# Layer borders with products issued ahead, and a ternary layer in bf16 parts

### Which function is being tuned?

```python
def _L1_ffn_ref(...):                       # gated: Hadamard-turned weights
    x = jax.nn.silu(x_gate) * x_up          # 256 -> 1024
    ...                                     # 1024 -> 256
def _L2_attn_ref(...):
    u = jnp.einsum('bld,rd->blr', x, Wu) + bu
    v = jnp.einsum('bld,rd->blr', x, Wv) + bv
    h = jax.nn.relu(jnp.einsum('bld,hd->blh', x, Wg1) + bg1)
    gates = jax.nn.sigmoid(jnp.einsum('blh,rh->blr', h, Wg2) + bg2)
    global_out = jnp.cumsum(u * gates, axis=1) * (v * gates)
    return t_out + jnp.einsum('blr,rd->bld', global_out, Wu.T[:R, :])   # t_out: depthwise conv, width 3
def _L2_ffn_ref(x, W_fc, W_proj):
    w1 = _ternary_weight(W_fc, GROUP)       # w + (q * scale in bf16 - w), q in {-1, 0, 1}
    h = jnp.square(jax.nn.relu(jnp.einsum('bsd,hd->bsh', x, w1)))
    return jnp.einsum('bsh,dh->bsd', _rms_norm(h), _ternary_weight(W_proj, GROUP))
def _L3_ffn_ref(...):
    h = jax.nn.silu(g) * u                  # dequantised weights
    return jnp.einsum('bsi,hi->bsh', h, Wd)
```

### What does the change do?

Six things are done.

- glu_pe no longer goes through chunks_pe: it waits for the residual sum right ahead of the down products, not ahead of the up products of the next chunk. l2_pe and l2f_pe do the same.
- During and behind the four down turns of layer 1's last chunk, TensorE makes layer 2's products for chunk 0 and the first ones of chunk 1; ScalarE and VectorE have their counterparts there. The buffers of layer 2 are set (and so its weights loaded) after the first tail of layer 1's gated part.
- The first four up turns of the ternary part stand ahead of the last tail's turns of layer 2.
- In the ternary part the up products are bf16: the weight is q * scale in bf16 alone, x is split into three bf16 parts (high and middle by ScalarE, residuals by VectorE, beginning inside layer 2), and three products take the place of one in f32. The steps of the ternary weight that subtracted and added w for the first matrix are gone.
- There the up turns of chunk c+1 alternate with half down turns of chunk c; ScalarE squares the hidden rows and GpSimd only adds; mean and root of a chunk are taken in the middle of the next chunk's turns.
- In the last gated part the first two up turns stand ahead of the last tail's turns of layer 3's attention.

```diff
-def glu_pe(k, pe, a, s, down_ready, between=None):
+def glu_pe(k, pe, a, s, between=None, early=0, front=None):
...
+    up(0, early)
+    for c in range(NC):
         if c + 1 < NC:
             up(c + 1)
         else:
             pe.wait_ge(a.h_s, HT * NC)
+        pe.wait_ge(k.r_done, NC * s + c)
         for j in range(TPC):
             for it in range(HT):
                 last = pe.matmul(f_tile(k, j), a.h[:, c % 2, it, P * j:P * (j + 1)], a.down[:, it, :],
                                  start=it == 0, stop=it == HT - 1)
-        return last
...
+            if j == TPC - 1:
+                last.then_inc(k.f_ready, 1)
+            if front and c == NC - 1:
+                front(j)
+        if c >= 1:
+            tail_pe(k, pe, NC * (s + 1) + c - 1, c - 1)
+    if front:
+        front(TPC)
+    tail_pe(k, pe, NC * (s + 2) - 1, NC - 1)
...
 def glu_dve(...):
     for c in range(NC):
         if c + 1 < NC:
             hidden(c + 1)
-        tail_dve(k, dve, st, NC * s + c, c)
+        elif front:
+            front(0)
+        tail_sum(k, dve, NC * s + c, c)
+        tail_stats(k, dve, st, NC * s + c)
+        if front and c == NC - 1:
+            front(1)
+        tail_norm(k, dve, NC * s + c, c)
...
 def l1f_pool(k, pool, st):
     for c in range(NC):
         tail_pool(k, pool, st, 3 * NC + c)
+        if c == 0:
+            l2_set(k, pool)
...
+def l2_early_pe(k, pe, j):
+    if j == 0:
+        pe.wait_ge(k.l2.ld, 16 * 10)
+        pe.wait_ge(k.l1f.h_s, HT * NC)
+        l2_hidden_pe(k, pe, 0)
+    if j == 1:
+        l2_gates_pe(k, pe, 0, 0)
+    if j == 2:
+        l2_gates_pe(k, pe, 0, 1)
+    if j == TPC:
+        l2_hidden_pe(k, pe, 1)
+        l2_gates_pe(k, pe, 1, 0)
...
+def l2_early_act(k, act, i):
+    if i == 0:
+        act.wait_ge(k.l2.ld, 16 * 10)
+        l2_hidden_act(k, act, 0)
+        l2_gate_act(k, act, 0, 0)
+        l2_gate_act(k, act, 0, 1)
+    if i == 1:
+        l2_hidden_act(k, act, 1)
+        l2_gate_act(k, act, 1, 0)
...
+def l2_early_dve(k, dve, st, i):
+    if i == 0:
+        dve.wait_ge(k.l2.ld, 16 * 10)
+        l2_conv(k, dve, st, 0)
+        for r in range(KT):
+            l2_sums(k, dve, st, 0, r)
+            l2_gated(k, dve, 0, r)
+    if i == 1:
+        l2_sums(k, dve, st, 1, 0)
...
 def l2_dve(k, dve, st):
+    l2_gated(k, dve, 1, 0)
+    l2_sums(k, dve, st, 1, 1)
+    l2_gated(k, dve, 1, 1)
+    l2_conv(k, dve, st, 1)
     for c in range(NC):
...
+        tail_sum(k, dve, NC * 4 + c, c)
+        tail_stats(k, dve, st, NC * 4 + c)
+        if c == NC - 1:
+            l2f_hidden(k, dve, 0)
+        tail_norm(k, dve, NC * 4 + c, c)
+        dve.wait_ge(k.xn_done, NC * 4 + c + 1)
+        if c >= 2:
+            x_low(k, dve, c - 2)
+        if c >= 1:
+            x_residual(k, dve, c - 1)
...
 def l2_pe(k, pe):
...
+    pe.wait_ge(k.l2f.part, len(TERNARY_DVE))
+    for it in range(EARLY2):
+        l2f_up(k, pe, 0, it)
+    tail_pe(k, pe, NC * 6 - 1, NC - 1)
+EARLY2 = 4
...
+def x_high(k, act, c):
+    act.activation(a.XP[:, c, 0, :, :], k.XT[:, :, CH * c:CH * (c + 1)], ACT.Copy).then_inc(a.x_cast, 1)
+def x_middle(k, act, c):
+    act.wait_ge(a.x_res, c + 1)
+    act.activation(a.XP[:, c, 1, :, :], a.xr, ACT.Copy).then_inc(a.x_cast, 1)
+def x_residual(k, dve, c):
+    dve.wait_ge(a.x_cast, X_HIGH[c])
+    if c >= 1:
+        dve.wait_ge(a.x_low, c)
+    dve.tensor_tensor(a.xr, k.XT[:, :, CH * c:CH * (c + 1)], a.XP[:, c, 0, :, :], ALU.subtract).then_inc(a.x_res, 1)
+def x_low(k, dve, c):
+    dve.wait_ge(a.x_cast, X_MIDDLE[c])
+    dve.wait_ge(a.x_res, c + 1)
+    dve.tensor_tensor(a.XP[:, c, 2, :, :], a.xr, a.XP[:, c, 1, :, :], ALU.subtract).then_inc(a.x_low, 1)
+def l2f_up(k, pe, c, it):
+    n = HT * c + it
+    if it == 0:
+        pe.wait_ge(a.x_low, c + 1)
+    if n >= 2:
+        pe.wait_ge(a.r_s, n - 1)
+    for kt in range(KT):
+        for part in range(3):
+            last = pe.matmul(k.PS[:, n % 2, :], a.up[:, kt, P * it:P * (it + 1)], a.XP[:, c, part, kt, :],
+                             start=(kt, part) == (0, 0), stop=(kt, part) == (KT - 1, 2))
+    last.then_inc(a.mm, 1)
...
 def l2f_pe(k, pe):
...
+    for it in range(EARLY2, HT):
+        up(0, it)
+    for c in range(NC):
+        if c + 1 < NC:
+            up(c + 1, 0)
+            up(c + 1, 1)
+        pe.wait_ge(a.h_s, HT * (c + 1))
+        pe.wait_ge(k.r_done, NC * 5 + c)
+        for d in range(2 * TPC):
+            if d == TPC:
+                squares(c)
+            down(c, d // 2, d % 2)
+            if c + 1 < NC and d + 2 < HT:
+                up(c + 1, d + 2)
+        if c >= 1:
+            tail_pe(k, pe, NC * 6 + c - 1, c - 1)
+    tail_pe(k, pe, NC * 7 - 1, NC - 1)
...
 def l2f_act(k, act, st):
...
+            if it >= 1:
+                square(c, it - 1)
...
 def l2f_pool(k, pool, st):
     def squares(c):
...
-                st.link(pool.tensor_tensor(a.sq, h, h, ALU.mult))
-                st.link(pool.tensor_tensor(acc, acc, a.sq, ALU.add))
...
+            pool.tensor_tensor(acc, acc, a.sq[:, it % 2, :], ALU.add).then_inc(a.add_s, 1)
+            if it == 5 and c >= 1:
+                root(c - 1)
...
 def l3_pe(k, pe):
...
+    pe.wait_ge(k.l3f.w, L3F_PIECES + 4)
+    for it in range(EARLY3):
+        glu_up(k, pe, k.l3f, 7, 0, it)
     tail_pe(k, pe, NC * 8 - 1, NC - 1)
+EARLY3 = 2
```

More of the change, by code:

```diff
@@ L1397, in glu_alloc, with glu_up, up @@
     a.sil_s, a.h_s = s(name + "_silu"), s(name + "_hidden")
-def glu_pe(k, pe, a, s, down_ready, between=None):
+def glu_up(k, pe, a, s, c, it):
     PS = k.PS
-    def up(c):
+    n = HT * c + it
+    if it == 0:
         pe.wait_ge(k.xt_done, NC * (s - 1) + c + 1)
[L1405 to L1418, removed]
+    if n >= 2:
+        pe.wait_ge(a.sil_s, n - 1)
+    for kt in range(KT):
+        last = pe.matmul(PS[:, n % 2, :], a.gate[:, kt, P * it:P * (it + 1)], k.XT[:, kt, CH * c:CH * (c + 1)],
+                         start=kt == 0, stop=kt == KT - 1)
+    last.then_inc(a.g_mm, 1)
+    if n >= 2:
+        pe.wait_ge(a.h_s, n - 1)
+    for kt in range(KT):
+        last = pe.matmul(PS[:, 2 + n % 2, :], a.up[:, kt, P * it:P * (it + 1)], k.XT[:, kt, CH * c:CH * (c + 1)],
+                         start=kt == 0, stop=kt == KT - 1)
+    last.then_inc(a.u_mm, 1)
+def glu_pe(k, pe, a, s, between=None, early=0, front=None):
+    def up(c, first=0):
+        for it in range(first, HT):
+            glu_up(k, pe, a, s, c, it)
             if between:
                 between(c, it)
-    def main(c):
+    up(0, early)
+    for c in range(NC):
         if c + 1 < NC:
@@ L1453, in glu_act, with glu_dve @@
     for c in (NC - 2, NC - 1):
+        if front:
+            front(c - NC + 2)
         tail_act(k, act, NC * (s + 1) + c, c)
-def glu_dve(k, dve, st, a, s, up_scale=None, between=None):
+def glu_dve(k, dve, st, a, s, up_scale=None, between=None, front=None):
     def hidden(c):
@@ L1663, in l2_sp @@
         sp.dma_start(dst, src).then_inc(a.ld, 16)
-def l2_pe(k, pe):
[L1667 to L1697, removed]
@@ new lines, in l2_hidden_pe, with l2_gates_pe @@
+def l2_hidden_pe(k, pe, c):
+    a, PS = k.l2, k.PS
+    pe.wait_ge(k.xt_done, NC * 3 + c + 1)
+    if c >= 1:
+        pe.wait_ge(a.hs_s, c)
+    for kt in range(KT):
+        last = pe.matmul(PS[0:64, 0, :], a.wg1[:, kt, :], k.XT[:, kt, CH * c:CH * (c + 1)], start=kt == 0, stop=kt == KT - 1)
+    last.then_inc(a.hmm, 1)
+def l2_gates_pe(k, pe, c, r):
+    a, PS = k.l2, k.PS
+    X = lambda kt: k.XT[:, kt, CH * c:CH * (c + 1)]
+    n = KT * c + r
+    if n >= 1:
+        pe.wait_ge(a.u_s, n)
+    for kt in range(KT):
+        last = pe.matmul(PS[:, 2, :], a.wu[:, kt, P * r:P * (r + 1)], X(kt), start=kt == 0, stop=kt == KT - 1)
+    last.then_inc(a.umm, 1)
+    pe.wait_ge(a.hs_s, c + 1)
+    if n >= 1:
+        pe.wait_ge(a.g_s, n)
+    pe.matmul(PS[:, 1, :], a.wg2[:, P * r:P * (r + 1)], a.hs, start=True, stop=True).then_inc(a.gmm, 1)
+    if n >= 1:
+        pe.wait_ge(a.v_s, n)
+    for kt in range(KT):
+        last = pe.matmul(PS[:, 3, :], a.wv[:, kt, P * r:P * (r + 1)], X(kt), start=kt == 0, stop=kt == KT - 1)
+    last.then_inc(a.vmm, 1)
@@ L1713, in l2_act @@
 def l2_act(k, act, st):
     a, PS = k.l2, k.PS
[L1715 to L1720, removed]
-        for r in range(KT):
[L1722 to L1729, removed]
+    l2_gate_act(k, act, 1, 1)
@@ L1730, in l2_act @@
+    for c in range(2, NC):
+        l2_hidden_act(k, act, c)
+        for r in range(KT):
+            l2_gate_act(k, act, c, r)
+        act.wait_ge(a.conv, c)
+        tail_act(k, act, NC * 5 + c - 2, c - 2)
+        act.wait_ge(k.xt_done, NC * 4 + c - 1)
+        if c >= 3:
+            x_middle(k, act, c - 3)
+        x_high(k, act, c - 2)
     act.wait_ge(a.conv, NC)
     for c in (NC - 2, NC - 1):
+        if c == NC - 1:
+            for n in range(2):
+                l2f_relu(k, act, n)
@@ L1740, in l2_pool @@
     pool.memset(a.hs, 0.0).then_inc(a.z, 1)
+def l2_pool(k, pool, st):
     for c in range(NC):
```

(202 more changed lines are left out.)

98 lines of the change are left out of this document (61 added, 37 removed).

### Where does the old version spend its time?

One profiled execution on the slowest core, in us unless ns is written; L12 is line 12 of the kernel. 1 busy time (PEld: TensorE's weight loads), 2 busy tenths in 40 slices (PEclk: granted clock), 3 DMA queues, 4 the chain that ended last, 5 costly groups with the idle time before them and its releaser, 6 DMA issues.

```text
span 1773.4 us, 25371 instructions
## 1 busy us (share of the span) xinstructions
PE 1645.1 (93%) x9788; PEld 981.3 (55%) x9788; DVE 1038.8 (59%) x1863; ACT 767.8 (43%) x1757; POOL 407.4 (23%) x456
## 2 busy tenths in 40 slices
PE   7999879999999999999997888977999999979998
PEld 4666544433333334545563545764777777764556
DVE  4666577787787773433444853316777777842222
ACT  3421335667667776331111121116677777731111
POOL 2321000001010002200000057604555545630000
PEclk9998879999999999999998999988999999989999
DMA  5000220000000002010000030000000020000000
GB/s 175 2 8 13 60 73 2 1 2 1 1 1 2 1 1 101 0 49 0 1 1 15 1 119 1 1 6 1 7 1 7 1 81 1 1 1 0 12 12 24
DMA packets 28360, 34.95 MB, mean 20 GB/s; under 512 B 5713, under 2 KB 24722, under 8 KB 27730
## 3 DMA queue, kind: packets, MB, share of 16 engines
q1 hardware_dynamic: 28242, 33.35, 6.0%
HBM read 23.74 MB, written 2.10 MB: 15 GB/s over the span
## 4 chain that ended last, share of the span: by engine, by line
PE 80%; DVE 11%; POOL 3%; ACT 3%; issue 3%; DMA 0%; SPq 0%; POOLq 0%; DVEq 0%; ACTq 0%
PE PS L1157 8%; PE PS L1144 7%; PE PS L1116 6%; PE PS L1410 6%; PE PS L1416 6%; PE PS L2274 6%; PE PS L1431 5%; DVE arena L1325 3%; PE PS L2263 3%; PE PS L2241 3%; PE PS L1938 2%; PE PS L1921 2%; PE PS L339 2%; PE PS L2217 2%; PE PS L1193 2%
## 5 line engine op out<-in xcount | busy, mean ns | idle before, releaser
L1247 ACT ACTIVATE arena<-PS 128x512 f32<-128x512 f32 (+3 forms) x640 | 320.4, 535 | 175.3 <-PE PS L1144 77.4
L1325 DVE TENSOR_REDUCE arena<-PS 128x1 f32<-128x1024 f32 (+7 forms) x320 | 329.9, 1061 | 97.5 <-PE PS L1118 69.6
L1144 PE MATMUL PS<-arena 99*128 99x512 bf16 (+3 forms) x640 | 205.8, 353 | 1.4 <-ACT arena L1247 1.0
L1116 PE MATMUL PS<-arena 96*128 96x512 bf16 (+3 forms) x640 | 179.0, 358 | 18.3 <-DVE arena L1325 17.5
L190 POOL TENSOR_TENSOR rstd<-ve,mhalf 128x4 f32<-128x4 f32 x32 | 32.3, 1008 | 574.8 <-DVE ve L218 574.6
L185 ACT ACTIVATE XT<-PS 128x1024 f32<-128x1024 f32 x32 | 32.8, 1025 | 279.9 <-PE PS L178 279.9
L1157 PE MATMUL PS<-arena 128*32 128x512 f32 (+3 forms) x1280 | 150.5, 542 | 2.8 <-ACT arena L1253 1.7
L1144 PEld LDWEIGHTS PS<-arena 99*128 99x128 bf16 x640 | 60.6, 99 | 147.5 <-ACT arena L1247 115.9
L1410 PE MATMUL PS<-XT,arena 128*128 128x512 f32 x256 | 122.7, 602 | 4.8 <-DVE R L200 3.5
L2376 ACT ACTIVATE arena<-arena 128x128 f32<-128x128 f32 x256 | 123.4, 487 | 1.4 <-DVE arena L2553 1.4
L1416 PE MATMUL PS<-XT,arena 128*128 128x512 f32 x256 | 121.4, 597 | 0.0
(11 more groups left out here) (239 smaller groups left out, 2811.5 us busy)
## 6 DMA issues: line engine op xcount, KB each, us to landing
arena<-arena SPq DMA_DIRECT2D x55, 128.0 KB, 2.4
XT<-in_L_attn_xT SPq DMA_DIRECT2D x4, 512.0 KB, 6.6
X<-in_L_attn_x SPq DMA_DIRECT2D x4, 512.0 KB, 9.4
arena<-in_L_attn_out_w SPq DMA_DIRECT2D x1, 2048.0 KB, 7.8
out<-X SPq DMA_DIRECT2D x4, 512.0 KB, 2.9
arena<-in_dmask SPq DMA_DIRECT2D x1, 1024.0 KB, 5.8
arena<-in_L_ffn_W_up SPq DMA_DIRECT2D x1, 1024.0 KB, 5.3
arena<-in_L_ffn_W_gate SPq DMA_DIRECT2D x1, 1024.0 KB, 7.4
```

Of the source, the lines that this page charges most:

```text
L1116: last = pe.matmul(flat[:, o:o + w], q, a.KS[0:SROWS, CH * kc:CH * kc + w], start=True, stop=kc < c)
L1144: last = pe.matmul(PS[:, b, lo:CH], a.KS[0:rows, P * j:P * (j + 1)], a.QS[0:rows, G1 * g + r, CH * c + lo:CH * (c + 1)], start=True, stop= ...
L1247: act.activation(a.PB[:, n % 3, r, lo:CH], PS[:, 4 + x % 3, lo:CH], ACT.Exp, scale=D0 ** -0.5).then_inc(a.e2, 1)
L1325: dve.tensor_reduce(dst, src, AX.X, ALU.max, negate=True).then_inc(a.m1, 1)
```

### How long did it take before?

| what | value |
|---|---|
| median of 3 runs | 1777.15 us (1771.39 to 1779.97) |
| the profiled execution: its time, its span | 1775.2 us, 1773.4 us |
| PE busy | 1645.1 us (93%) |
| DVE busy | 1038.8 us (59%) |
| ACT busy | 767.8 us (43%) |
| POOL busy | 407.4 us (23%) |
| mean granted TensorE clock | 0.966 |
| chain that ended last, by engine | PE 80%, DVE 11%, POOL 3%, ACT 3%, issue 3% |
| last down stage of layer 1's gated part starts | 925.15 us |
| layer 2's attention part, about | 952 to 1033 us |
| ternary part, about | 1033 to 1169 us |
| PE busy in 1033.4 to 1083, and in 1083 to 1168.9 | 44.89 of 49.6 us, 76.68 of 85.9 us |
| last gated part | from 1591 us |

### What did the forecast say?

TensorE was taken to bound the kernel (93% of the span). Savings of 12 + 14 + 11 + 10 + 3 = 50 us, 3 off for new waits, gave 1777 - 47 = 1730 us, range 1716 to 1749.

### What happened to the run time?

Faster: a run takes 2.6% less time than it did.

The changed kernel takes 1729.78 us (median of 4 runs, 1725.2 to 1732.34), the kernel before 1775.08 us (median of 4). The ratio is 0.9742, with a 95% interval of 0.9713 to 0.9771: about 45 us or 2.6% faster.

The account below looks back on a forecast made before the run.

Parts of the forecast that it names:

- Layer 1 to layer 2: Border from the gated layer's last sum to layer 2's first, 43.8 us: moving some 16 us of products saves 12 us.
- Inside layer 2: VectorE gets up to 6 us of subtractions inside layer 2, partly where it waits now; the stretch counted as unchanged.
- Layer 2 to the first ternary sum: Layer 2's last sum to the ternary layer's first, 55.6 us ended by GpSimd's chain: about 42 us, 14 less.
- 3 us for new waits: First ternary chunk: 3 us taken off the 50 us sum of savings for new waits there.
- From the first to the fourth ternary sum: Behind the first ternary sum: three up stages at 10.6 instead of 14.00 us, mean and root off the path: 11 less.
- Layer 3 to the last gated part: Border after layer 3's last sum: two turns of up products (6.9 us) fill it, slow start goes: 9 to 11 less.
- the residual waits of both gated parts: Both gated layers: the residual sum, 1.24 us, no longer holds up the up products: 3 to 4 us less.
- The way to the other side: Ternary up turns: bf16 products at 0.43 us each cost 27 us more; with VectorE's chain 15 longer, about 1785; slower 0.02.

### Why was the prediction right in its sum, and wrong in its steps?

The prediction said 1730 us, 47 us less, and 1729.8 was measured. One of its five terms failed outright, two came out near their number for other reasons than given, and that the total fits is luck.

**The main cause.** The gain is TensorE's idle time, and the lower clock that follows it, taken away by the order of the work; the bf16 arithmetic adds nothing on balance. The two borders of gated parts, with the gated parts themselves, give 25.4 of the 39.6 us found in the touched code. With the two early turns of the last gated part taken back, the end of the kernel takes 8.6 us more. With layer 2's first products back behind the gated part, that border takes 3.9 to 5.5 us more, and the early loading of layer 2's weights gives another 5.8. The other 14 us lie between layer 2's first residual sum and the ternary part's fourth: 179.6 us before, 165.4 with bf16 parts, and 165.2 with the new order but f32 products, where the whole kernel takes 1730.9 us. Within the ternary part one reordering is shown to matter by itself: with up and down turns no longer alternating, it takes 9.8 us more. Which reordering would carry the gain with f32 products was not measured.

**Layer 1 to layer 2: 12 us expected, 9.7 found.** The same code took 1.7 us less there in seven of the other executions, so 11.3 is the more usual figure. The forecast named the mixing of the products between the down turns as the source. By itself the mixing gives 3.9 to 5.5 us. The rest is that the weights no longer come late: TensorE had waited 4.0 us for that DMA, and with early weights but the products still behind the gated part the stretch went from 59.1 to 53.3 us.

**Inside layer 2: counted as unchanged, 0.8 us longer.** The forecast let VectorE's subtractions fall partly into waits. Three of 1.2 us each start in this stretch, and without the middle and low part it took 42.6 us instead of 45.3, so they cost 2.7: hardly any of it was hidden. That 42.6 is 1.9 less than before; why is not shown, the likely reason being that the next chunk's products no longer wait for the residual sum.

**Layer 2 to the first ternary sum: 14 us expected, 11 after 3 us for new waits; 3.4 found. This step failed.** The prediction read from the chain of waits that GpSimd's squares and adds ended this stretch. That was so: in the kernel before, VectorE's first ternary sum waited 17.2 us for GpSimd, and TensorE then 6.52 us for the sum:

```profile
DVE R L203 <- POOL arena L1985: 17.2, 1, 17.2
1084.81 15.62 PE L1921 MATMUL PS<-XT,arena 128*128 128x512 f32 x32 [6.52 <-DVE R L203]
```

It took that chain away and let TensorE's own work be what remains. But the change puts a new chain there. Each chunk of x is cast by ScalarE, subtracted by VectorE, cast again and subtracted again, in line with the tails, and the ReLUs and hidden rows stand behind these in the same queues. TensorE idled 1.1, 4.2 and 3.9 us between 1012 and 1043 us, and its granted clock was 0.83 there. The second idle time was the wait for casts before the fifth turn, the third for the subtractions of chunks 2 and 3, which took 2.30 and 2.10 us beside GpSimd's adds where others of that size took 1.23. With the second and third part of x left out and the same products on TensorE, this stretch took 43.8 us instead of 52.2, near the 42 that were forecast without new waits. The mis-sized term is the 3 us for new waits: they measured 8.4 us here, and 11.1 with the share inside layer 2. The Trainium skill, "SBUF — State Buffer", section "Who interferes with whom", says that a VectorE instruction with two inputs in SBUF contends with a GpSimd one that reads SBUF. The trace agrees: 1.23 us alone, 2.29 us at 1034.13 us, within four adds of GpSimd. DMA transfers ran at that time too, 170 GB/s in the mean of 1012 to 1043 us; but the subtraction at 1061.94 us took 2.31 us beside GpSimd's adds with no transfer running, so GpSimd alone suffices.

The timeline of VectorE in the changed kernel, one low-part subtraction without GpSimd at work and two beside it:

```profile
1009.29 1.23 DVE L2063 TENSOR_TENSOR arena<-arena 128x1024 bf16<-128x1024 f32 x1
...
1034.13 2.29 DVE L2063 TENSOR_TENSOR arena<-arena 128x1024 bf16<-128x1024 f32 x1
...
1061.94 2.31 DVE L2063 TENSOR_TENSOR arena<-arena 128x1024 bf16<-128x1024 f32 x1
```

The timeline of GpSimd over the second and the third:

```profile
1030.71 6.83 POOL L2186 TENSOR_TENSOR arena<-arena 128x512 f32<-128x512 f32 x4 [1.12 <-ACT arena L2159]
...
1061.89 3.48 POOL L2186 TENSOR_TENSOR arena<-arena 128x512 f32<-128x512 f32 x2 [0.78 <-ACT arena L2159]
```

The prediction also credited the four early turns of this border, the move of the squares to ScalarE and the earlier root. With the turns or the squares taken back alone, the stretch grew by 0.3 us, with mean and root late again by 1.6. That the casts hide them is the likely reading; no run takes them back without the casts.

**From the first to the fourth ternary sum: 11 us expected, 11.6 found, for another reason than given.** The price of a turn was right: 1.29 us for six bf16 products, 1.72 for two in f32. The count was not. The forecast put three up stages behind the first sum, at 3.4 us each; in the program and in both traces only those of chunks 2 and 3 stand there (64 f32 records before, 29.6 us). Two stages make 6.8 us, and 6.7 is what bf16 gives: with f32 products and the new order this stretch took 74.6 us, with bf16 67.9. The other 4.9, from 79.5 to 74.6, come from the order alone. The bf16 share also takes the alternation: without it the same bf16 turns took 76.5 us, since VectorE is held 6.2 us by each tail and the up turns stop after four, where down products could run.

**Layer 3 to the last gated part: 9 to 11 us expected, and 3 to 4 for the residual waits of both gated parts; 11.2 and 4.5 found.** From the last sum of layer 3's attention to the first of the gated part the time fell from 80.9 to 69.7 us. The early turns give 8.6 of it: 5.9 us of idle time and 2.6 of the slower clock. Filling works in full here, as nothing but the tail was in the way. The rest are a dropped wait for a copy (1.16 us), which the forecast did not name, and a less slow start (1.5). The residual waits gave 2.3 us in layer 1's gated part and 2.2 in the last; no run takes them back alone, so this split is read from the marks.

**The sum.** The touched stretches give 39.6 us in the two profiled executions, 7.4 less than the 47 forecast: 7.6 too many at the ternary border, 2.3 at layer 2's and 0.8 inside layer 2, against 0.6 too few in the ternary part and 2.7 around the last gated part and the residual waits. 5.1 more come from code that the change does not touch, where the clock of one execution differs from another's. And the forecast subtracted 47 from 1777 us, while the kernel before measured 1775.1 in the comparison. So 1730 was met by luck. The way to the other side that was named, bf16 products as dear as f32 records, did not come: 1.29 us a turn.

### What carries over to other kernels?

Ahead of a border, look for work of the next stage that needs only what is ready, and put it between products whose engine would otherwise wait for a tail; it pays where the chain left behind is short, and there pays twice, by the idle time and by the clock. Before products are made cheaper by splitting an operand, write down the casts and subtractions with the engine and the queue place of each: here 32 turns, each 0.43 us cheaper (about 14 us of TensorE's time), were paid for with 11 us of waits for two of the three parts, most of it at the one place where nothing could hide them, and the kernel was no faster than with f32 products. Before a saving per stage is multiplied, count in the program how many such stages stand inside the stretch. If a stage alternates between two products, let the one that needs no other engine run beside the tail.

### What did the runs show of the hardware?

- TensorE's clock has two levels in these records, 2.4 and 1.2 GHz. Behind an idle time of 3.87 us, six records of an up turn took 2.74 us instead of 1.29, and then eight records of a half down turn 3.39 us at 1042.99; at 1047.68 the same eight took 1.73 us. The Trainium skill, "TensorE: Matmul & The Clock Gate", Part 1, says that the array's clock is halved unless the engine has been busy. The trace agrees, by 0.83 granted in 1012 to 1043 us, with the engine busy 21.8 of 31 us, and 1.00 in 1064 to 1132 us, busy 66.8 of 68.
- In code that no variant touched, the first 745 us varied by 10.6 us between profiled executions (742.3 to 752.9, eleven executions). A variant's effect is better read between two marks in its trace than from its whole time, where it is under 5 us.
- Three bf16 products of 512 columns take 0.64 us (six took 1.29), one in f32 0.86 (four records 1.72 us for two).
- A subtraction of 128 x 1024 values on VectorE, both inputs in SBUF, took 1.23 us alone and 2.31 us at 1061.94 beside GpSimd's adds, with the DMA queues idle.
